# Another order of the prologue of a two-layer hybrid kernel, joined small loads, and another place for z in step 0

## What was changed

The column weights and the per-head rows become part of the constants' load, and the three per-channel loads become one. The weights of the later groups are issued behind the store of the cumulative sums and the load that reads them back. The XT of the second token tile is scaled on VectorE. TensorE issues 16 instead of 10 warming matmuls at the start and 3 more behind the transposes, sums after two units instead of three, makes both `repeated_sums` ahead of the projection to B and C, and projects z of step 0 behind the next group's channels. VectorE takes four heads' distances and two units' tokens over from ScalarE; the first takes its minimum with zero, so that its exponential needs no sign.

```diff
-IDENT, TRI, FIRST_END = 0, 128, 256
+IDENT, TRI, COLS, ROWS, FIRST_END = 0, 128, 256, 264, 408
...
+        CHAN = sb("CHAN", [P, UNITS, TAPS + 1 + PRE + 1])
...
             sp.dma_start(WB[:, :, :], wbcdt).then_inc(wb_loaded, 16)
-            sp.dma_start(COL[:, :, :], cols).then_inc(cols_loaded, 16)
-            sp.dma_start(ROW[:, :], rows[0:3 * NH].partition_broadcast(P)).then_inc(rows_loaded, 16)
             load_conv(0)
-            sp.dma_start(CH[:, :, :], chan).then_inc(chan_loaded, 16)
-            sp.dma_start(STATE[:, :, :], state).then_inc(chan_loaded, 16)
-            sp.dma_start(NW[:, :], inw).then_inc(chan_loaded, 16)
+            sp.dma_start(CHAN[:, :, :], chan).then_inc(chan_loaded, 16)
             load_heads(0)
             load_conv(1)
-            load_out(0)
-            load_heads(1)
-            load_out(1)
             sp.wait_ge(cumt_ready, 1)
...
             load_decays(1)
+            load_out(0)
+            load_heads(1)
+            load_out(1)
...
-            act.wait_ge(cols_loaded, 16)
-            xt_out(0, scale=lambda k: COL[:, 0, k:k + 1])
-            act.wait_ge(rows_loaded, 16)
+            act.wait_ge(consts_loaded, 16)
+            act.wait_ge(xt_in_psum, 1)
+            for k in range(KD):
+                ins = act.activation(XT[:, k, 0:P], PS[6][:, k * P:k * P + P], ACT.Identity, scale=COL[:, 0, k:k + 1])
+            ins.then_inc(xt_ready, NT)
...
-            act.activation(flat_th(ncum), PS[3][:, 0:NT * NH], ACT.Copy, scale=-1.0)
-            act.activation(flat_th(eend), PS[3][:, P:P + NT * NH], ACT.Exp)
-            act.activation(flat_th(ecum), PS[3][:, 0:NT * NH], ACT.Exp).then_inc(cum_ready, 1)
+            act.activation(flat_th(ncum), PS[3][:, 0:NT * NH], ACT.Copy, scale=-1.0).then_inc(act_self, 1)
             conv_begin(2)
             conv_tanh(0)
             conv_begin(3)
             conv_tanh(1)
-            act.wait_ge(wb_in_psum, 2)
-            act.copy(BCT[:, :, :], halves(PS[0])).then_inc(bc_ready, 1)
-            tokens_out(0)
-            act.wait_ge(cum_ready, 1)
+            act.activation(flat_th(eend), PS[3][:, P:P + NT * NH], ACT.Exp)
+            act.activation(flat_th(ecum), PS[3][:, 0:NT * NH], ACT.Exp).then_inc(cum_ready, 1)
+            act.wait_ge(act_self, 3)
             act.wait_ge(sums_in_psum, 1)
             decay(0, range(4, GH), False)
+            act.wait_ge(wb_in_psum, 2)
+            act.copy(BCT[:, :, :], halves(PS[2])).then_inc(bc_ready, 1)
             conv_tanh(2)
+            tokens_out(0)
             conv_tanh(3)
-            act.wait_ge(sums_in_psum, 2)
-            decay(0, range(4))
-            decay_exp(0)
-            for u in range(1, GC):
-                tokens_out(u)
+            tokens_out(1)
+            act.wait_ge(distance_ready, 1)
+            act.activation(E[:, 0, 4:GH, :], E[:, 0, 4:GH, :], ACT.Exp, scale=-1.0)
+            act.wait_ge(abs_ready, 2)
+            act.activation(E[:, 0, 0:4, :], E[:, 0, 0:4, :], ACT.Exp).then_inc(decay_ready, 1)
...
             dve.wait_ge(consts_loaded, 16)
+            dve.wait_ge(xt_in_psum, 2)
+            for k in range(KD):
+                ins = dve.tensor_scalar(XT[:, k, P:2 * P], PS[7][:, k * P:k * P + P], COL[:, 0, k:k + 1], None, ALU.mult)
+            ins.then_inc(xt_part_ready, 1)
...
             conv_taps((0, 1))
-            for u in range(2):
-                conv_silu(u)
+            conv_silu(0)
             conv_taps((2, 3))
+            conv_silu(1)
+            dve.wait_ge(cum_ready, 1)
+            dve.wait_ge(sums_in_psum, 2)
+            for h in range(4):
+                ins = dve.tensor_scalar(E[:, 0, h, :], PS[0][:, h * P:h * P + P], ncum[:, 0, h:h + 1], 0.0, ALU.add, ALU.min)
+            ins.then_inc(abs_ready, 1)
             conv_silu(2)
...
+            for u in range(2, GC):
+                dve.wait_ge(xc_in_psum, u + 1)
+                dve.tensor_scalar(XTOK[:, 0, :, u * P:u * P + P], unit_bank(u)[:, 0:T].rearrange("p (t c) -> p t c", t=NT),
+                                  0.5, None, ALU.mult).then_inc(xtok_ready, 1)
...
-            keep_warm(PS[0], 10)
+            keep_warm(PS[0], 16)
             pe.wait_ge(consts_loaded, 16)
             transpose_xn(0)
+            keep_warm(PS[3], 3)
+            pe.wait_ge(wb_loaded, 16)
             pe.wait_ge(xt_ready, NT)
-            pe.wait_ge(wb_loaded, 16)
...
-            for u in range(3):
+            for u in range(2):
                 up(u)
...
-            up(3)
+            for u in range(2, GC):
+                up(u)
...
+            repeated_sums(1)
+            repeated_sums(0)
             for n in range(2):
-                ins = project(PS[0][:, n * T:n * T + T], lambda k: WB[:, k, n * (NS + NH):n * (NS + NH) + NS], lambda k: XT[:, k, :])
+                ins = project(PS[2][:, n * T:n * T + T], lambda k: WB[:, k, n * (NS + NH):n * (NS + NH) + NS], lambda k: XT[:, k, :])
             ins.then_inc(wb_in_psum, 1)
             to_tokens(0)
-            repeated_sums(1)
             pe.wait_ge(bc_ready, 1)
+            pe.wait_ge(cum_ready, 1)
...
-            repeated_sums(0)
...
-            pe.wait_ge(xtok_ready, 1)
-            project_z(0)
             for u in range(1, GC):
                 to_tokens(u)
             pe.wait_ge(distance_ready, 1)
+            pe.wait_ge(abs_ready, 2)
             for u in group_units(0):
                 up(u)
+            pe.wait_ge(xtok_ready, 1)
+            project_z(0)
```

More of the change, by code:

```diff
@@ L80, in link, with program @@
         self.eng.wait_ge(self.sem, self.n)
-def program(nc, x, consts, last_consts, rows, cols, wx, wz, wbcdt, wout, chan, state, inw, h0, small, w3, wo3, t3,
+def program(nc, x, consts, last_consts, rows, wx, wz, wbcdt, wout, chan, h0, small, w3, wo3, t3,
             wu2, wd2, wu6, bu6, wd6, wg6, bd6, w5, wo5, out):
@@ L97, in program @@
         K, KL = sb("K", [P, FIRST_END]), sb("KL", [P, LAST_END])
-        ident, tri = K[:, IDENT:TRI], K[:, TRI:FIRST_END]
+        ident, tri = K[:, IDENT:TRI], K[:, TRI:COLS]
+        COL, ROW = K[:, COLS:ROWS].rearrange("p (a k) -> p a k", k=KD), K[:, ROWS:FIRST_END]
         dist, query_pos, earlier = KL[:, DIST:QPOS], KL[:, QPOS:EARLIER], KL[:, EARLIER:OWN_HEAD]
@@ L105, in program @@
         half = sb("half", [P, NT])
-        COL = sb("COL", [P, 4, KD])
-        ROW = sb("ROW", [P, 3 * NH])
         X, XN, XT = sb("X", [P, NT, D]), sb("XN", [P, NT, D]), sb("XT", [P, KD, T])
@@ L119, in program @@
         WXH, WXL = (sb(n, [P, KD, STEP_UNITS * P], FP32R) for n in ("WXH", "WXL"))
-        STATE = sb("STATE", [P, UNITS, PRE])
-        CH, NW = sb("CH", [P, UNITS, TAPS + 1]), sb("NW", [P, UNITS])
+        CHAN = sb("CHAN", [P, UNITS, TAPS + 1 + PRE + 1])
+        CH, STATE, NW = CHAN[:, :, 0:TAPS + 1], CHAN[:, :, TAPS + 1:TAPS + 1 + PRE], CHAN[:, :, TAPS + 1 + PRE]
         with ExitStack() as mixer_only:
@@ L193, in program @@
         AV = G[:, 1, 0:8 * LD].rearrange("p (h d) -> p h d", h=8)
-        consts_loaded, x_loaded, rows_loaded, cols_loaded, wb_loaded = (
-            sem(n) for n in ("consts_loaded", "x_loaded", "rows_loaded", "cols_loaded", "wb_loaded"))
-        chan_loaded, CHAN = sem("chan_loaded"), 3 * 16
+        consts_loaded, x_loaded, wb_loaded, chan_loaded = (
+            sem(n) for n in ("consts_loaded", "x_loaded", "wb_loaded", "chan_loaded"))
         wx_loaded, wz_loaded, wo_loaded, h0_loaded, rb_loaded = (
@@ L404, in _ @@
                     sp.dma_start(T3[:, :], t3).then_inc(small_loaded, 16)
-                    sp.dma_start(GATE[:, 0, :], rows[3 * NH:3 * NH + D].partition_broadcast(P)).then_inc(small_loaded, 16)
-                    sp.dma_start(SLOPE[:, :], rows[3 * NH + D:3 * NH + D + LH].partition_broadcast(P)).then_inc(small_loaded, 16)
+                    sp.dma_start(GATE[:, 0, :], rows[0:D].partition_broadcast(P)).then_inc(small_loaded, 16)
+                    sp.dma_start(SLOPE[:, :], rows[D:D + LH].partition_broadcast(P)).then_inc(small_loaded, 16)
             for q in range(N2 // 4, N2 // 2):
@@ L449, in _ @@
             pool.wait_ge(xt_ready, NT)
+            pool.wait_ge(xt_part_ready, 1)
             chain.link(pool.tensor_copy(XH[:, :, :], XT[:, :, :]))
@@ L513, in channels_low @@
                 pool.tensor_tensor(WXL[:, :, :], unit_weights(group_units(n)[0]), WXH[:, :, :].bitcast(FP32), op=ALU.subtract).then_inc(wxl_ready, 1)
-            pool.wait_ge(rows_loaded, 16)
+            pool.wait_ge(consts_loaded, 16)
             left_of_state(0)
@@ L621, in _, with xt_out @@
         def _(act):
-            def xt_out(layer, scale=None):
+            def xt_out(layer):
                 for t in range(NT):
                     act.wait_ge(xt_in_psum, NT * layer + t + 1)
[L625 to L631, removed]
+                    act.copy(XT[:, :, t * P:t * P + P], PS[6 + t][:, 0:D].rearrange("p (k t) -> p k t", k=KD)).then_inc(xt_ready, 1)
             def conv_begin(u):
@@ L670, in decay @@
```

(57 more changed lines are left out.)

## The computation

```python
xn = rms(x, norm_w)
z, xc, B, C, dt = split(xn @ in_proj_w.T)          # 3072, 3072, 128, 128, 48 columns
conv_out = conv_b + sum(conv_w[k] * xp[:, k:k + s] for k in range(4))   # xp: conv_state, then xc
x_ssm = silu(conv_out)
dt = softplus(dt + dt_bias)
def step(h, ins):                                   # over tokens, A = -exp(A_log)
    h = exp(A * dt_t) * h + B_t * x_t
    return h, einsum('bhnp,bhn->bhp', h, C_t) + D_param * x_t
y = rms(ys, inner_norm_w) * silu(z)
x = x + y @ out_proj_w.T
```

## Where the time went without the edit

| | before |
|---|---|
| time, median of 3 runs | 299.3 us (298.42 to 299.55) |
| the profiled execution's own time | 300.67 us |
| span of the slowest core, core 0 | 298.9 us, mean granted clock 0.973 |
| spans of the other cores | 292.6 (core 2, clock 1.000) to 298.5 us |
| busy on core 0: TensorE, VectorE, ScalarE, GpSimd | 276.0, 219.3, 181.1, 203.2 us |

### Profiler output for the unedited kernel

One profiled execution on the slowest core, in us unless ns is written; L12 is line 12 of the kernel. 1 busy time (PEld: TensorE's weight loads), 2 busy tenths in 40 slices (PEclk: granted clock), 3 DMA queues, 4 the chain that ended last, 5 costly groups with the idle time before them and its releaser, 6 DMA issues.

```text
span 298.9 us, 5556 instructions; the slowest of 8 cores (292.6 to 298.9 us)
## 1 busy us (share of the span) xinstructions
PE 276.0 (92%) x1800; PEld 230.7 (77%) x1808; DVE 219.3 (73%) x529; ACT 181.1 (61%) x499; POOL 203.2 (68%) x211
## 2 busy tenths in 40 slices
PE   6799999999999989878999996898999979999994
PEld 2687787878888868668999974498999957585573
DVE  3367988888898967849988886469999844446434
ACT  1389997979979693446987841367776503132122
POOL 3373799999999988378999888567999521103001
PEclk9599999999999999999988999999999989999999
DMA  6976398877665599057000000000000000000000
GB/s 102 252 263 190 73 298 228 225 299 263 212 244 180 108 318 348 2 159 299 3 0 3 1 2 0 1 0 2 2 1 3 0 0 2 0 2 0 0 0 21
DMA packets 11389, 30.71 MB, mean 103 GB/s; under 512 B 2240, under 2 KB 3424, under 8 KB 10976
## 3 DMA queue, kind: packets, MB, share of 16 engines
q1 hardware_dynamic: 11360, 30.35, 32.9%
HBM read 30.16 MB, written 0.18 MB: 102 GB/s over the span
## 4 chain that ended last, share of the span: by engine, by line
PE 39%; DVE 15%; issue 5%; ACT 4%; POOL 4%; DVEq 0%; POOLq 0%; ACTq 0%
PE BANKS L1555 5%; PE BANKS L1556 5%; PE BANKS L1557 5%; PE BANKS L1577 3%; PE BANKS L1578 3%; PE BANKS L1579 3%; PE BANKS L1715 2%; PE BANKS L1370 2%; POOL rstd L430 2%; PE BANKS L1355 2%; PE BANKS L1732 1%; ACT RBE L670 1%; DVE M L1047 1%; POOL RBE L550 1%; DVE XD L1147 1%
## 5 line engine op out<-in xcount | busy, mean ns | idle before, releaser
L539 POOL TENSOR_TENSOR UL<-WU,UH 128x512 fp32r<-128x512 f32 x40 | 51.8, 1294 | 11.7 <-ACT UH L785 9.5
L1555 PE MATMUL BANKS<-XH,UH 128*128 128x256 f32 x152 | 43.6, 287 | 0.0
L1556 PE MATMUL BANKS<-XL,UH 128*128 128x256 f32 x152 | 43.2, 284 | 0.0
L1557 PE MATMUL BANKS<-XH,UL 128*128 128x256 f32 x152 | 43.1, 284 | 0.0
L545 POOL TENSOR_TENSOR DL<-WD,DH 128x256 fp32r<-128x256 f32 x40 | 29.8, 745 | 1.4 <-ACT DH L790 1.4
L1557 PEld LDWEIGHTS BANKS<-XH,UL 128*128 128x128 f32 x152 | 29.5, 194 | 0.0
L1555 PEld LDWEIGHTS BANKS<-XH,UH 128*128 128x128 f32 x152 | 29.4, 193 | 0.0
L1556 PEld LDWEIGHTS BANKS<-XL,UH 128*128 128x128 f32 x152 | 29.4, 193 | 0.0
L670 ACT ACTIVATE RBE<-RBE,ncum 128x128 f32<-128x128 f32 x88 | 27.9, 394 | 0.0
L1167 DVE SCALAR_TENSOR_TENSOR X<-BANKS,CW,X 128x256 f32<-128x256 f32 x64 | 27.9, 474 | 0.0
L1493 PEld LDWEIGHTS BANKS<-XTOK,M 128*128 128x128 f32 x192 | 23.2, 192 | 2.0 <-issue 1.0
(11 more groups left out here) (301 smaller groups left out, 768.6 us busy)
## 6 DMA issues: line engine op xcount, KB each, us to landing
RBE<-cum_rows SPq DMA_DIRECT2D x11, 512.0 KB, 6.0
WU<-in_wu SPq DMA_DIRECT2D x10, 512.0 KB, 9.3
WX<-in_wx SPq DMA_DIRECT2D x6, 512.0 KB, 8.3
WZ<-in_wz SPq DMA_DIRECT2D x6, 512.0 KB, 7.9
WO<-in_wout SPq DMA_DIRECT2D x6, 512.0 KB, 9.1
WD<-in_wd SPq DMA_DIRECT2D x10, 256.0 KB, 9.4
H<-in_h SPq DMA_DIRECT2D x6, 256.0 KB, 8.6
WX<-in_w SPq DMA_DIRECT2D x1, 1024.0 KB, 6.9
```

The lines of the kernel that those rows point to most:

```text
L539: pool.tensor_tensor(UL[:, n % RING, :], WU2[:, n % N2, :], UH[:, n % RING, :].bitcast(FP32), op=ALU.subtract).then_inc(ul_ready, 1)
L1555: pe.matmul(to, high, XH[:, k, :], start=k == 0, stop=False)
L1556: pe.matmul(to, high, XL[:, k, :], start=False, stop=False)
L1557: ins = pe.matmul(to, low, XH[:, k, :], start=False, stop=k == KD - 1)
```

## Measured

Run time went down by 0.7%.

| | before | after |
|---|---|---|
| time, median | 298.89 us (5 executions) | 297.11 us (5 executions, 295.78 to 322.66) |
| ratio of the times, 95% interval | | 0.993 (0.9901 to 0.996) |
| profiled execution's own time | 300.67 us | 297.41 us |
| span of the slowest core | 298.9 us, core 0 | 295.5 us, core 0 |
| busy on core 0: TensorE, VectorE, ScalarE, GpSimd | 276.0, 219.3, 181.1, 203.2 us | 273.7, 219.8, 178.5, 203.2 us |

The change makes the kernel 0.7% faster. (Now and then an execution is lengthened by a lowered clock of a whole die, as the one of 322.66 us, and so is the profiled one before, at about 0.81 in stretches behind 40 us on cores 4 to 7 and behind 150 us on cores 0 and 1; the ratios and counts here leave such executions out.)

The account below looks back on a forecast made before the run. The prediction took one prologue chain, from the transposed x to step 0's decays and channels, as the bound. Core 0's mask 2.5 to 3.7 us earlier, plus some tenths, should end the slowest core some 2.3 us earlier: 297.0 us, range 294.8 to 299.7.

Parts of the forecast that it names:

- the first projection: Prologue, normalised x to B and dt on TensorE: starts at 8.0 to 9.2 us, takes 1.46 us, ends at 9.5 to 10.7.
- mechanism forecast for the prologue: Prologue: joined column load, shared scaling, TensorE kept busy and sums after two units start the mask 2.5 to 3.7 us earlier on core 0.
- M of step 0: Decayed mask opening step 0: follows the cumulative sums by 10.5 us (9.3 before), so starts at 22.1 to 23.3 us.
- every later step follows the prologue: Whole kernel: all later steps follow the prologue's one chain, so what the chain gains the span should gain.
- forecast of 297.0 us: Whole kernel: slowest of eight cores ends some 2.3 us earlier; range 294.8 to 299.7 us, chance of faster 0.62.
- The sums: Prologue, cumulative sums: start at 11.6 to 12.8 us, behind the first projection and a softplus of 2 us.
- some tenths more: Step 0 on TensorE: projecting the next channels in front of z gains some tenths of a microsecond more.
- The later weights are not missed: Early steps: issuing the later groups' weight loads later causes no loss; no size given.
- A slower kernel: Prologue: six added warming matmuls at 0.43 us delay transposes to 8.0 us, TensorE's clock still falls: 300.8 us; chance of slower 0.13.

## Looking back

### Why the prediction was right, and where its steps failed

**The main cause.** On the slowest cores the prologue ran late for two reasons that the change removes together: TensorE ran it at half speed, and the small loads and the first channel weights came late. Before, seven of the eight cores took 2.36 to 2.72 us for the first projection (the normalised x to B and dt); after, all eight took 1.43 to 1.46 us. The cumulative sums started at 16.50 us on the latest core before and at 13.43 us after, and the mask M, with which step 0 begins on VectorE, at 25.76 and 23.05 us. This is the mechanism forecast for the prologue, and trials of the parts bear it out: M of step 0 on the latest core comes at 25.03 us with the longer warming alone in the old kernel, at 24.49 us with the joined loads alone, at 22.52 us with both. With the warming taken out of the changed kernel it is 24.03 us, with its small loads apart 26.03 us.

**How much of it reaches the time.** The prediction held that every later step follows the prologue, so that the span gains what M of step 0 gains. That did not hold. On core 0 M of step 0 is 2.83 us earlier; step 0 gives back 1.04 us of it and step 1 1.76 us, and steps 2 to 10 win 0.99 us. At M of step 11 1.02 us are left (115.76 against 116.78 us). About 0.35 us more come from a stage of the second mixer (see the last section). These 1.4 us are most of the 1.8 us between the medians (298.89 and 297.11 us); where the rest comes from is not shown. The forecast of 297.0 us came that close in part by luck: it had the gain of the prologue about right, but nothing for what the next steps gave back and nothing for what came in later.

The clock is part of it, not the whole. Before, the slowest core's mean granted clock was below 0.99 in 26 of 29 executions; such cores (112 of 232 cases) took 295.6 us, the others 293.9 us. After, it was 0 of 32 cases, and the mean longest span fell from 296.9 to 294.9 us. But with the longer warming alone in the old kernel the cases fell to 5 of 64, and the time stayed (ratio 0.9997). Nor does the mean tell one place of loss from another, as the fall at 128 to 133 us after the change shows.

**No single part carries it.** With the added warming taken out of the changed kernel the ratio was 0.9953, with its small loads apart 0.996, with the later weights put back 0.9935, with z put back 0.9951. Put into the old kernel, the warming alone gave 0.9997 and the joined loads alone 0.9969. Warming keeps TensorE fast, but a late landing of the first channel weights still idles it: in the changed kernel with the loads apart one core waited 2.78 us for them, and its sums started at 15.87 us. The joined loads bring the weights, but do not warm. The two together in the old order bring the sums to 13.2 us at the latest on all cores, and then the later weights' traffic takes the gain: the read of the sums held step 1 for 0.9 to 2.7 us on six cores. With those weights moved behind it as well, but the old order of the engines' work, the ratio was 0.9964; the channel weights of group 2 held step 1 for 0.6 to 3.5 us, and three cores lost the clock in the wait. That the new order is needed for the time is not shown, since the interval of that kernel (0.9939 to 0.9989) overlaps that of the changed one (0.9901 to 0.996). Which piece of the order keeps the clock up there was not tried on its own.

**Step by step.**

- The first projection was to start at 8.0 to 9.2 us and take 1.46 us. It started at 8.72 us on core 0, at 7.6 us on the earliest core, and took 1.43 to 1.46 us. Right. The gain lies in its length more than its start (9.03 us before): the longer warming put the transposes of core 0 back from 6.52 to 7.46 us and used up most of what the joined column load and the shared scaling had won.
- The sums were to start at 11.6 to 12.8 us, two microseconds behind the projection. They started at 12.2 to 13.4 us. This step missed a wait, which is on all eight cores: VectorE now scales half of x first, so its addition of the residual runs 9.76 to 11.47 us on core 0 (1.71 us, 0.69 before), and the addition of the bias to dt, ready at about 10.2 us, has to stand behind it until 11.50 us. The addition lies beside GpSimd's subtraction (9.66 to 10.92 us). The Trainium skill, "SBUF — State Buffer", section "SBUF: two separate sides", says that a VectorE operation with two SBUF inputs and a GpSimd operation that reads SBUF hold a shared port pair as an exclusive lock, so that the later one is blocked. The trace agrees: the addition takes 1.71 to 1.72 us beside the subtraction on all eight cores and 0.69 us without it on all eight before, and on core 0 it ends 0.55 us after the subtraction does.
- M of step 0 was to follow the sums by 10.5 us. It followed by 9.6 us on core 0 (22.93 - 13.32). This miss set off the last one by luck, so that M of step 0, forecast for 22.1 to 23.3 us, came at 21.9 to 23.1 us on the eight cores.
- Projecting the next channels ahead of z (the gate's projection) in step 0 was to bring "some tenths more". Step 0 became longer by 1.0 us (8.16 against 7.12), since z now stands between M and its use: TensorE takes M up 2.54 us after its start, before 1.48. Against the changed kernel with z put back, M of step 1 is still 0.56 us earlier on core 0 (31.09 against 31.65 us), but M of step 2 is 0.49 us later (40.67 against 40.18). The tenths are not there by then.
- "The later weights are not missed" was wrong; these are the output, z and state weights whose loads the change moves behind the sums' round trip. They are not waited for themselves, but their loads are issued between 17 and 21 us, and the channel weights of group 2, issued behind them at 22.41 us on core 0, land at about 34 us. ScalarE waits 1.3 to 2.1 us for them on five of eight cores. With the later weights put back, that wait is gone and one of 0.2 to 1.6 us for the read of the sums appears; the time is the same (0.9935). By M of step 2 core 0 had nothing left of its 2.83 us (40.67 against 40.70 us). About 1 us came back from there to M of step 11 (75.1 us, before 76.1): the five cores that waited for the channel weights take 75.1 us for this stretch and the three others 76.0, so the wait costs its core a good part less than its length. Why was not tested.
- A slower kernel was to come if the six added warming matmuls ran at 0.43 us each, pushed the transposes to 8.0 us, and the clock still fell later. The sixteen took 6.45 us on core 0, the last six 2.21 us, the transposes started at 7.46 us, and the clock stayed at 1.00 up to 128 us.

The two profiles differ by 3.4 us in span, more than the times do. Behind M of step 11 the old profile's core 0 needs 182.1 us and the new one's 179.7 us. The old one has a lowered clock there between 150 and 166 us and between 244 and 248 us, the new one between 128 and 133 us, all in code that the change does not touch. Cores with the full clock need 178.7 to 178.8 us there before and 178.5 to 178.6 us after.

### What to carry to other kernels

When eight cores are timed by the slowest, look at every core of a profile and at its granted clock: a prologue change that gives nothing on the fast core (0.29 us later here) can still be worth 0.7% by what it does for the slow ones. Follow an early gain to the end: of 2.83 us in the prologue 0.03 us were left two steps later and 1.02 us at the last step. Parts that guard against the same loss must be tested both by taking each out and by putting each in, since here each taken out cost at most half of the gain and each put in alone brought half or less, by ratios whose intervals overlap. A load that is moved turns an earlier start into a wait for the load behind it (an issue at 22.41 us landed at about 34 us here), so ask of every moved load which one now lands behind it.

### What the runs showed of the hardware

A wait far from the change vanished with it. In the second mixer, VectorE's second product stands behind ScalarE's exponential. Core 3 of the old kernel, then core 4 of the changed one:

```profile
185.94 0.49 ACT L855 ACTIVATE G<-G,T 64x128 f32<-64x128 f32 x1
...
186.91 0.28 DVE L1230 TENSOR_TENSOR G<-BANKS,G 64x128 f32<-64x128 f32 x1 [0.86 <-ACT G L855]
```

```profile
185.37 0.49 ACT L846 ACTIVATE G<-G,T 64x128 f32<-64x128 f32 x1
...
185.96 0.28 DVE L1232 TENSOR_TENSOR G<-BANKS,G 64x128 f32<-64x128 f32 x1 [0.48 <-ACT G L846]
```

ScalarE ends at 186.43 and VectorE starts at 186.91, 0.48 us later; in the changed kernel it is 0.10 us (185.86 to 185.96). All the profiles show a difference of that size behind M of step 11: the cores with the full clock need 178.7 to 179.0 us from there to their end in the old kernel and in four trials made from it, and 178.4 to 178.6 us in the changed kernel and in four trials made from it. So some 0.35 us of the gain on every core comes from there. The code of that stage is the same; why it waits was not found.

The granted clock of the record does not tell everything: core 4 of the old kernel shows 1.00 throughout the prologue, and yet its first projection took 2.71 us, against 2.72 us on cores with 0.50 and 1.46 us on core 2 with 1.00.

The clock also falls far from the change. At 128 to 133 us it costs a core some 1.2 us behind M of step 11 (179.7 against 178.5 us in the changed kernel).
